# First attention: maxima placed by need, operand loads in threes, normalising moved off VectorE, last pair's units longest first

**Trace summary.** How to read it: one execution, slowest core, us unless ns; L and a number is a source line. 1 busy time by engine, 2 the same in 40 slices (tenths; PEclk the granted TensorE clock), 3 DMA queues, 4 the chain that set the end, 5 groups by cost and what they waited for, 6 DMA issues and landing times. The chain is left out here.

```text
span 1344.4 us, 21240 instructions; the slowest of 8 cores (1329.8 to 1344.4 us)
## 1 busy us (share of the span) xinstructions
PE 1114.6 (83%) x7584; PEld 797.8 (59%) x7584; DVE 820.2 (61%) x1825; ACT 650.8 (48%) x1062; POOL 246.4 (18%) x279
## 2 busy tenths in 40 slices
PE   2926989999999999984699993589999999984886
PEld 2823434344444444434588873478888888874775
DVE  4335687778788787816555557455555555543786
ACT  3401465566666666674522236234435444344444
POOL 2010010101011110102100003242221321201664
PEclk9955698799999999997699996789999999996999
DMA  3891003033030312003110100210111101004840
GB/s 94 201 121 24 1 2 49 9 41 45 6 48 2 49 22 29 2 1 86 24 25 16 25 0 1 55 32 1 32 32 33 32 1 32 17 1 145 228 148 9
DMA packets 38419, 57.93 MB, mean 43 GB/s; under 512 B 9963, under 2 KB 30253, under 8 KB 35885
## 3 DMA queue, kind: packets, MB, share of 16 engines
q1 hardware_dynamic: 38317, 56.57, 19.9%
HBM read 47.57 MB, written 8.72 MB: 42 GB/s over the span
## 5 line engine op out<-in xcount | busy, mean ns | idle before, releaser
L1277 DVE TENSOR_REDUCE n_pieces<-n_M 128x1 f32<-128x512 f32 (+3 forms) x640 | 348.0, 602 | 66.1 <-PE n_M L1166 59.0
L1166 PE MATMUL n_M<-keys,queries 48*128 48x512 f32 (+2 forms) x640 | 246.3, 465 | 59.3 <-DVE n_pieces L1277 26.8
L1191 PE MATMUL n_S<-queries,keys 50*128 50x512 f32 (+2 forms) x640 | 235.2, 452 | 13.7 <-DMA queries<-n_rows 11.5
L1166 PEld LDWEIGHTS n_M<-keys,queries 48*128 48x128 f32 x640 | 117.4, 200 | 202.8 <-DVE n_pieces L1277 142.8
L1247 ACT ACTIVATE N<-n_S 128x1024 f32<-128x1024 f32 (+3 forms) x160 | 141.2, 898 | 76.3 <-PE n_S L1191 74.3
L1247 ACT ACTIVATE X<-n_S 128x1024 f32<-128x1024 f32 (+3 forms) x160 | 140.4, 900 | 77.9 <-PE n_S L1191 76.0
L1191 PEld LDWEIGHTS n_S<-queries,keys 50*128 50x128 f32 x640 | 108.2, 193 | 26.5 <-DMA queries<-n_rows 12.3
L1561 PE MATMUL w_O<-w_rowsH,w_ptH 128*128 128x256 f32 x320 | 96.2, 301 | 3.6 <-DVE w_ptL L1744 2.8
L1637 ACT CAST w_ptH<-w_TR 128x512 fp32r<-128x512 f32 x80 | 46.8, 585 | 103.9 <-PE w_TR L1544 103.9
L1561 PE MATMUL w_O<-w_rowsH,w_ptL 128*128 128x256 f32 x320 | 90.2, 282 | 0.0
L1491 PE MATMUL w_S<-xH,w_reach 128*128 128x512 f32 x256 | 89.0, 399 | 1.4 <-DVE w_reach L1696 1.4
(11 more groups left out here) (283 smaller groups left out, 2578.1 us busy)
## 6 DMA issues: line engine op xcount, KB each, us to landing
split_qk<-f_stage SPq DMA_DIRECT2D x32, 256.0 KB, 5.9
e_wS<-in_expert_weights SPq DMA_DIRECT2D x4, 1920.0 KB, 23.8
keys<-split_qk SPq DMA_DIRECT2D x48, 128.0 KB, 6.7
queries<-split_qk SPq DMA_DIRECT2D x48, 128.0 KB, 7.7
X<-in_L_attn_x SPq DMA_DIRECT2D x8, 512.0 KB, 8.0
e_wS<-in_expert_weights SPq DMA_DIRECT2D x2, 1536.0 KB, 13.8
e_gate<-gates SPq DMA_DIRECT2D x4, 704.0 KB, 21.6
queries<-n_rows SPq DMA_DIRECT2D x128, 2.0 KB
```

The lines of the kernel that those rows point to most:

```text
L1166: m = pe.matmul(out[:, 0:max(width, 2 * P)], ops.side(queries, h)[:, p % 2, i * P:(i + 1) * P], ops.side(keys, h)[:, p % 2, c * TQ:c * TQ ...
L1191: m = pe.matmul(S[:, n % 2, h, at:TQ], ops.side(keys, h, 2)[:, p % 2, j * P:(j + 1) * P], ops.side(queries, h, 2)[:, p % 2, qi * TQ + at:( ...
L1277: dve.tensor_reduce(pieces[:, k % 2, h, i % BQ, c:c + 1], src[:, 0:width], AX.X, ALU.max)\
```

**Timings so far.**

| what | us |
|---|---|
| median of 3 runs | 1350.69 (1339.16 to 1399.49) |
| profiled execution, its own time | 1346.11 |
| its span on the slowest core | 1344.4 |
| spans of the 8 cores | 1329.8 to 1344.4 |
| PE busy, whole span | 1114.6 (83%) |
| DVE busy, whole span | 820.2 (61%) |
| ACT busy, whole span | 650.8 (48%) |
| POOL busy, whole span | 246.4 (18%) |

**Computes.**

```python
x = x + _layernorm(_L0_attn_ref(_layernorm(x, axis=-1), L0_attn_w_project, L0_attn_w_out), axis=-1)
x = x + _layernorm(_L0_ffn_ref(...), axis=-1)
x = x + _layernorm(_L1_attn_ref(...), axis=-1)
x = x + _layernorm(_L1_ffn_ref(...), axis=-1)

# _L0_attn_ref: q, k, v of x @ w_project.T, 16 heads of HEAD_DIM = 16
att = jnp.einsum('bhqd,bhkd->bhqk', q, k) / math.sqrt(HEAD_DIM)
att = jnp.where(causal[None, None, :, :], jnp.float32(-1000000000.0), att)
att = jax.nn.softmax(att, axis=-1)
out = jnp.einsum('bhqk,bhkd->bhqd', att, v)
out = jnp.transpose(out, (0, 2, 1, 3)).reshape(b, s, d)
return jnp.einsum('bsd,od->bso', out, w_out)
```

**Change tried.** Seven things in the first attention. The number of maxima done by step s is the smallest even number by which each unit's maxima are done `LEAD` (now 4) double steps ahead of its first, counting back at 4.2 per double step (8 for the first pair). A unit's R comes four maxima behind its last one (or at the latest before its first H), where it came at the start of a later double step. The units of the last pair run from `qi` 3 to 0. W's result is copied out of the ring by ScalarE; VectorE takes the reciprocal from that copy at a new step N, a double step later, and GpSimd multiplies. So W's slot in the ring is released by ScalarE, and X and R keep a count of their own. The operands of pair 0 alone are loaded in the block ahead, those of pair 1 at the start of the attention's block, and those of later pairs three transfers behind each of four PV steps, where all twelve were issued at one. Elsewhere, the norms lose an output that was not used, and the gated FFN some semaphore increments that nothing waited for (left out below).

```diff
@@ -739,7 +723,8 @@
     PART = 2 * HD
     ROWS = 3 * HD
     SIDE = P // 2
-    LOADED = 12 * 16
+    PIECES = 12
+    LOADED = PIECES * 16
 
     STAGES = 4
 
@@ -760,18 +745,17 @@
 
         return t[h * self.SIDE:h * self.SIDE + self.ROWS + extra]
 
-    def load(self, sp, p):
+    def load(self, eng, p, pieces):
+
         slot, done = p % 2, self.s_ops[p % 2]
-        for h in range(2):
+        for n in pieces:
+            h, which, r = n // 6, 1 - n // 3 % 2, n % 3
+            part = ((0, 0, 1), (0, 1, 0))[which][r]
             mine = slice((2 * p + h) * self.HD, (2 * p + h + 1) * self.HD)
-            for r, part in enumerate((0, 1, 0)):
-                at = h * self.SIDE + r * self.HD
-                sp.dma_start(self.keys[at:at + self.HD, slot, :].bitcast(F32),
-                             self.split[part, 1, mine, :]).then_inc(done, 16)
-            for r, part in enumerate((0, 0, 1)):
-                at = h * self.SIDE + r * self.HD
-                sp.dma_start(self.queries[at:at + self.HD, slot, :].bitcast(F32),
-                             self.split[part, 0, mine, :]).then_inc(done, 16)
+            at = h * self.SIDE + r * self.HD
+            into = (self.queries, self.keys)[which]
+            eng.dma_start(into[at:at + self.HD, slot, :].bitcast(F32), self.split[part, which, mine, :])\
+                .then_inc(done, 16)
 
     def stored(self, eng, e):
 
@@ -818,8 +802,7 @@
                             for last in range(e - STAGES + 1, e + 1):
                                 ops.stored(sp, last)
                             sp.wait_ge(s_clear, 2)
-                            ops.load(sp, 0)
-                            ops.load(sp, 1)
+                            ops.load(sp, 0, range(ops.PIECES))
 
             @block.gpsimd
             def _(pool):
@@ -988,51 +971,68 @@
 
 
     LAG = 2
-    LEAD = 5
+    LEAD = 4
+    PER_PAIR = NQ * (NQ + 1)
 
     def __init__(self):
-        self.units = [(p, qi) for p in range(PAIRS) for qi in range(NQ)]
+        self.units = [(p, qi) for p in range(PAIRS) for qi in (range(NQ) if p < PAIRS - 1 else reversed(range(NQ)))]
         double = [(k, jj) for k, (_, qi) in enumerate(self.units) for jj in range(2 * (qi + 1))]
+        first = [double.index((k, 0)) for k in range(len(self.units))]
         maxima, until = [], []
         for k, (_, qi) in enumerate(self.units):
             maxima += [("X", k, qi * BQ + i, c, h) for i in range(BQ) for c in range(qi + 1) for h in range(2)]
             until.append(len(maxima))
-        first = [n for n, (k, jj) in enumerate(double) if jj == 0]
+
+        def goal(s):
+
+            return min(len(maxima), max(2 * math.ceil((until[k] - max(0, at - self.LEAD - s) * (8 if k < NQ else 4.2)) / 2)
+                                        for k, at in enumerate(first)))
 
         steps, late = [], {}
-        done, turned, before = 0, 0, 0
-        for s in range(len(double) + self.LAG + 2):
-            near = [until[k] for k, at in enumerate(first) if at <= s + self.LEAD]
-            goal = min(len(maxima), max(near[-1], min(4 * s + 52, done + 6)))
-            new, settled, before, done = maxima[done:goal], before, done, goal
-            if s < len(double):
-                k, jj = double[s]
-
-                while turned < len(self.units) and (until[turned] <= settled or turned == k):
-                    if until[turned] > before:
-                        steps += new
-                        new = []
+        done, turned = 0, 0
+
+        def some(n):
+
+            nonlocal done, turned
+            for x in maxima[done:done + n]:
+                steps.append(x)
+                done += 1
+                if turned < len(until) and done >= min(until[turned] + 4, len(maxima)):
                     steps.append(("R", turned))
                     turned += 1
-                for j in (2 * jj, 2 * jj + 1):
-                    steps += new[:1] + [("H", k, j)] + new[1:2] + [("S", k, j)]
-                    new = new[2:]
+
+        some(goal(0))
+        for s in range(len(double) + self.LAG + 2):
+            due = goal(s)
+            if s < len(double):
+                for j in (2 * double[s][1], 2 * double[s][1] + 1):
+                    for kind in ("H", "S"):
+                        some(min(1, due - done))
+                        while kind == "H" and turned <= double[s][0]:
+                            steps.append(("R", turned))
+                            turned += 1
+                        steps.append((kind, double[s][0], j))
             if 0 <= s - self.LAG < len(double):
                 k, jj = double[s - self.LAG]
                 steps.append(("PV", k, jj))
                 if jj == 2 * self.units[k][1] + 1:
                     late[s + 1] = k
-            steps += new
+            some(due - done)
+            if s - 1 in late:
+                steps.append(("N", late.pop(s - 1)))
             if s in late:
-                steps.append(("W", late.pop(s)))
-        steps += [("W", k) for k in late.values()]
+                steps.append(("W", late[s]))
+        for k in late.values():
+            steps += [x for x in (("W", k), ("N", k)) if x not in steps]
         self.steps, self.at, self.count = steps, {}, {}
         for s in steps:
             kinds = [s[0]] + ["ring"] * (s[0] in "XRW")
+            kinds += ["exp"] * (s[0] == "S") + ["freed"] * (s[0] in "XR")
             kinds += ["diagonal"] * (s[0] == "S" and s[2] // BQ == self.units[s[1]][1])
             for kind in kinds:
                 self.at[kind, s] = self.count.get(kind, 0)
                 self.count[kind] = self.at[kind, s] + 1
+        self.ring = [s for s in steps if s[0] in "XRW"]
         self.last = {}
         for s in steps:
             if s[0] in ("X", "S", "PV"):
@@ -1074,12 +1075,12 @@
         s_ring, s_free, s_high = sem("ring"), sem("free"), sem("high")
         s_row = [sem(f"row{i}") for i in range(2)]
         s_piece, s_neg = sem("piece"), sem("neg")
-        s_scores, s_exp, s_diag, s_pv, s_oc, s_vp, s_inv = (
-            sem(n) for n in ("scores", "exp", "diag", "pv", "oc", "vp", "inv"))
+        s_scores, s_exp, s_diag, s_pv, s_oc, s_vp, s_raw, s_inv, s_rows = (
+            sem(n) for n in ("scores", "exp", "diag", "pv", "oc", "vp", "raw", "inv", "rows"))
 
         def scored(eng, k):
 
-            eng.wait_ge(s_scores, plan.at["S", plan.last["S", k]] + 1)
+            eng.wait_ge(s_scores, plan.at["exp", plan.last["S", k]] + 1)
 
         def offset(k, j):
 
@@ -1090,7 +1091,7 @@
             def _(sp):
                 def max_rows(k):
                     p, qi = plan.units[k]
-                    sp.wait_ge(s_free, plan.at["ring", ("R", k)] + 1)
+                    sp.wait_ge(s_free, plan.at["freed", ("R", k)] + 1)
                     for h in range(2):
                         for x in range(2):
                             at = h * ops.SIDE + ROWS + x
@@ -1098,16 +1099,19 @@
                                          rows[h * BQ:(h + 1) * BQ, k % 2, x, :].bitcast(F32)).then_inc(s_row[k % 2], 16)
 
 
+                ops.load(sp, 1, range(ops.PIECES))
                 for e in range(NQ * 4 - ops.STAGES, NQ * 4):
                     ops.stored(sp, e)
                 for step in plan.steps:
                     if step[0] == "R":
                         max_rows(step[1])
-                    elif step[0] == "PV" and step[2] == 0 and step[1] % NQ == 0 and 2 <= step[1] // NQ + 1 < PAIRS:
-                        p = step[1] // NQ + 1
-
-                        scored(sp, NQ * (p - 1) - 1)
-                        ops.load(sp, p)
+                    elif step[0] == "PV":
+                        p, n = step[1] // NQ + 1, plan.at["PV", step] % plan.PER_PAIR
+                        if 2 <= p < PAIRS and n < 4:
+                            if n == 0:
+
+                                scored(sp, NQ * (p - 1) - 1)
+                            ops.load(sp, p, range(3 * n, 3 * n + 3))
 
             @block.gpsimd
             def _(pool):
@@ -1137,20 +1141,30 @@
                     if ("diagonal", step) in plan.at:
                         _, k, j = step
                         n, at = plan.at["S", step], offset(k, j)
-                        pool.wait_ge(s_exp, n + 1)
+                        pool.wait_ge(s_exp, plan.at["exp", step] + 1)
                         square = probs[n % len(probs)][:, :, at:at + P]
 
                         pool.affine_select(out=square, in_=square, compare_op=ALU.is_ge, fill=0.0, base=0,
                                            pattern=[[0, 2], [1, P]], channel_multiplier=-1).then_inc(s_diag, 1)
                     elif step[0] == "PV" and step[2] == 0 and step[1] % NQ == 0 and 2 <= step[1] // NQ + 1 < PAIRS:
                         values(step[1] // NQ + 1)
+                    elif step[0] == "N":
+                        k = step[1]
+                        p, qi = plan.units[k]
+                        pool.wait_ge(s_inv, k + 1)
```

(66 more changed lines are left out.)

**Effect.** Change in run time: +3.4%.

The changed kernel takes 1390.47 us (median of 4 runs, 1385.13 to 1395.72) where the kernel before took 1346.76 us (median of 4 runs): 3.4% slower, ratio 1.0344, 95% interval 1.0269 to 1.0419. One run of the kernel before (1399.49 us) and some of the experiments, among them the profiled runs of the first three, were slowed down by a state in which cores of a die show a lower clock; the ratios leave such runs out, and those three profiles are read core by core.

What follows compares the result with a forecast made beforehand. It took TensorE, busy 91.36 us of 100 in the first attention, as the bound, with only its idle part to win. 1346 for the profiled execution, less 12, less 4, plus 8, gave about 1338 us, range 1318 to 1354.

Steps and rivals of the forecast that it cites:

- What bounds it: First attention: TensorE sets the pace, busy 91.36 us of 100; only its idle part, some 9 us, can be won.
- Waits given back, 12 us: First attention: of 38 us of TensorE waits for slots and the transposed maxima's weight load, a third comes back, 12 us.
- The start, 4 us: Start of first attention: twelve loads moved let it begin about 5 us earlier; the row's wait stays; 4 us counted.
- The last pair, 8 us back: Last pair: three transpositions only about one double step ahead of their scores cost 2 to 3 us each, 8 us.
- The strongest way to the other side: Every pair: row late, about 2 us for 8 long units more, no waits given back, 4 us won; near 1366 us.

Runs made afterwards that it cites:

- the first three: Changed kernel with last pair ascending, ratio 1.0231; with last pair's transpositions right behind their maxima, 1.0299; with last pair ascending and numbers of maxima of before, 1408.17 us.

**Why the prediction was wrong.**

It forecast 1338 us, 1% faster, in a range of 1318 to 1354; the time was 1390.47 us. The main cause of the slowdown is TensorE's granted clock. The new list of steps opens short light stretches (TensorE 0.68 and 0.70 busy over 2 us) at the start of each pair of heads, and a stall in the last pair, and behind them, at 18 of 40 such starts, the clock drops from 2.4 to 1.2 GHz, mostly for 10 to 31 us at a time. Pairs 1 to 6 went from 351.9 to 379.3 us (mean of the cores) with the same matmuls, while a pair in which the clock stayed up took 58.6 us after 58.0; the last pair went from 51.1 to 74.8. With the list of steps of before, and the moved normalising and loads left in, the kernel took 1.0007 of the time before (0.9974 to 1.0040).

**What bounds it.** The forecast said that TensorE sets the pace, busy 91.36 of 100 us, and that its idle 9 us were all that could be won. The first half held. The second left out the other direction: an engine that is that full can lose, too, and here how its remaining idle time was spread decided at which clock it ran. No term of the sum was for the clock, although the trace of before had its falls too (on one core 10 us at half clock at 347 us), and on most cores the clock had risen only some 45 us behind the first scores. This is the step that failed: the clock's term was put at nothing, and it cost nearly all of the 27.4 us that pairs 1 to 6 lost and, by half the time at the low clock, up to 20.3 of the 23.7 us of the last pair.

**Waits given back, 12 us.** The forecast took back 12 of 38 us in which TensorE waited for VectorE, by moving the normalising off VectorE and placing the transposition of a unit's maxima four maxima behind the last of them. Nothing came; this step failed as well. VectorE's wait for the transposed sums went away, as forecast, and ScalarE waits for them instead (52.4 us), but TensorE's wait for ring slots was 26.2 us before and 24.8 after. With the old list and only the normalising and the loads moved it was 30.4 to 32.7 us on the eight cores, where before it was 26.1 to 27.2: it was VectorE's reductions themselves, four in a double step, that held the slots. That the transposition's weight load would no longer wait was wrong also in its premise: before, too, four maxima stood between a unit's last one and its transposition; the wait went from 11.7 to 7.7 us. What changed was the transposition's place, from the start of a double step, behind the product with the values, into the middle of one.

**The start, 4 us.** The forecast let the stage begin 5 us earlier, with twelve loads moved behind it, and kept the wait of the first scores for their row of maxima. The first maximum came 2.5 us earlier, half of that. What was not foreseen is pair 0, 82.6 to 62.9 us, for 5.2 us more in the opening ahead of it. The new list places 44 maxima ahead of the first scores instead of 24, so 20 that stood in one run behind pair 0's first scores are gone from there, and the rows of the first units are ready in time. Before, every core waited for two of these rows, 8.6 to 11.5 us in all, the second in pair 0; after, none did. This is the second such wait on the slowest core before (L1191 is the matmul of the scores):

```profile
131.48 0.90 PE L1191 MATMUL n_S<-queries,keys 50*128 50x512 f32 x2 [3.81 <-DMA queries<-n_rows]
```

TensorE is fuller at the start, and its clock rises sooner. On core 0, before and after (busy us and instructions of TensorE's matmuls, its weight loads, VectorE, ScalarE and GpSimd, then the granted clock, the DMA share and GB/s):

```profile
100.00:120.00 20.00, 14.28 (x47) 8.43 (x46) 13.23 (x27) 4.24 (x6) 1.63 (x4) 0.50 0.00 1
120.00:140.00 20.00, 15.33 (x68) 6.29 (x67) 10.71 (x22) 6.83 (x9) 0.81 (x2) 0.50 0.01 2
```

```profile
100.00:120.00 20.00, 18.81 (x66) 9.82 (x68) 15.70 (x30) 6.55 (x9) 1.63 (x4) 0.50 0.01 2
120.00:140.00 20.00, 17.96 (x142) 9.27 (x140) 16.38 (x32) 12.16 (x17) 2.03 (x5) 0.99 0.00 1
```

That the list and not the loads did this is shown by the run with the old list and the new loads, where pair 0 took 86.6 us and each core still waited 8.6 to 10.4 us for two rows. The size is uncertain: in the six other runs with the new numbers of maxima, two of them with added matmuls, pair 0 took 62.0 to 76.4 us.

**The last pair, 8 us back.** The forecast priced three waits for the row at 2 to 3 us each, and that is what they were: 7.8 us in all on every core, the longest 2.9. The price came out though the transposition leads by less than the double step it was given. But the pair lost 23.7 us, three times that: the clock falls at the first of these waits and is half for much of what follows, at most 20.3 us of the 23.7 by half the time at the low clock. Here, too, the term for the clock was missing. With the transpositions moved to the start of a double step and three double steps ahead of the scores, the same order of units took 55.8 us and no core waited for a row. So the order itself cost little, 4.7 us against before with falls on two cores included; the late row and the clock behind it were the loss.

**The strongest way to the other side**, a row late in every pair and 1366 us, was not it either: each core had three waits for a row, all in the last pair.

**How the light stretches were told from other causes.** Two parts of the list make them. With the numbers of maxima of before and the transposition still in the middle of a double step, the kernel took 1408.17 us (one run), with 43 of 51 falls in the fourth unit of a pair, so the transposition's place is enough. With the new numbers and the transposition at the start of a double step it took 1.0372 of the time before, with falls at 35 of 40 starts; 11 of them came ahead of the transposition, where the three maxima in a row are all that is left of the new list; the other 24 came behind it, and as it now follows its unit's last maximum at once and waits for VectorE, these leave open which of the two it was. With both as before, 1 start in 40 had a fall. That it is the lightness, and not something else at these places, two runs with added matmuls of zeros show: 74 of them in the light stretches left no fall at any start and the kernel at 1397.54 us; 62 of them in another unit left 19 falls and 1430.73 us. The additions cost 3.0 and 3.7 us a pair by themselves (61.6 and 62.3 us for a pair without a fall).

The Trainium skill, page "TensorE: Matmul & The Clock Gate", section 🔬 Part 1: The HAM clock gate (the "warmup" mystery), says that a monitor of TensorE's activity sets how many clock pulses reach the array: "the default state is throttled, and activity releases the throttle". The trace agrees in part: on core 0 the clock was 0.50 from 69 us, when TensorE stood for its operands, to 120 us, and rose with TensorE 18.81 of 20 us busy; but in the fall at 478.7 us it stayed at 0.50 for 24 us with TensorE 9.86 of 10 us busy, so busy time in the profile does not tell when the clock comes back. The section "A second HAM failure mode: psum-queue depth-cycling" of the same page of the Trainium skill tells of a kernel in which short idle times between groups of matmuls, at the change of PSUM banks, are enough for the clock to go down and up again. The trace agrees: no idle time of TensorE in the 8 us ahead of a fall at the starts of pairs 1 to 6 was longer than 0.55 us, and the light stretches hold waits of 0.41 to 0.55 us for a ring of three PSUM banks.

What stays open: why the same light stretch lets the clock fall in some pairs and not in others, and whether the opening of the new list, joined to the steady state of the old one, keeps the 20 us of pair 0. The second was not tried.

**What to carry to other kernels.**

When TensorE is as full as here (91 of 100 us), look at stretches of a few microseconds and not at the mean: a new order of work that leaves the work and the total of waits alone can still gather the waits in one place and cost the clock. Ahead of such a change read the clock line of the page and the lightest stretches of before, and give the fall of the clock a term of its own in the sum. Here the list with few falls had two things at once: the bursts into the short ring spread evenly, four maxima in a double step, and the transposition of VectorE's result behind a long group of matmuls, not between two score matmuls whose result ScalarE waits for. Even numbers alone did not keep the clock up, nor did moving the transposition alone.

**What the runs showed of the hardware that was not expected.**

- A fall outlasts the light stretch ahead of it by far: of the 18 falls at pair starts eleven took 20 to 31 us, five 10, one 3 and one, on the slowest core, 75 us. Within one of 24 us TensorE was 9.86 of 10 us busy at the low clock. A pair with one fall of 24 us took 67.1 us, 8.5 more than one without.
- Matmuls of zeros, added into an open sum, hold the clock up: 1.00 over 372 us with them in the light stretches, 0.92 over 397 us with them elsewhere.
- The same list lets the clock fall on one core and not on another: the light stretch is there on all 8 cores in each of pairs 2 to 6 (0.67 and 0.68 busy), a fall in 18 of 40.
